# Routing a mixture of experts in parts during the attention ahead of it

### What does this kernel compute?

```python
h = tok(x); h = concat([cls_tok, h], axis=1)             # 64 x 37 x 128
h = h + attn(layernorm(h))
#   scores = einsum('bld,hd,bsd->bhls', q, mixing, k) + bias of the key
#   probs = softmax(scores / 4); ctx = probs @ v;  ctx @ Wd.T + bd
xt = layernorm(h)
#   c1 = softmax over the two best of xt @ g1             # 8 groups
#   c2 = softmax over the two best of xt @ g2[group]      # 8 experts a group
#   y = relu(xt @ W1[g,e] + b1) @ W2[g,e] + b2
h = h + sum(c1 * c2 * y)
```

### Which lines change?

The 19 tiles go in four batches (4, 5, 5 and 5 tiles). A tile becomes rows as soon as its last pair is through attention: one matmul of `hT` with `to_rows`, which holds the centering matrix beside the centered router weights, gives centered rows and logits, and ScalarE scales them. `h_tok` is no longer written there; `biases` turns `hT` by a matmul with the identity into the same accumulation as `b2`. Routing is a generator of six parts, one part after each attention step; GpSimd sends two scatters after a step. Attention's tokens, q, k and probabilities and one of three row buffers lie where the last 22 experts' weights will lie, so these are loaded later, 16 of them at the end of attention, six after batch 1 is scattered. The pages are filled in the first eight pairs instead of the second half. The logits and the projection use other places in PSUM.

By the schedule, rows are made in steps 5, 7, 9, 10, 12, 17 to 21, 23, 27 to 31 and 36 to 38, the routings begin at steps 11, 21, 30 and 39, and attention ends with step 34.

```diff
-BATCHES = (0, 5, 12, TILES)
-LARGEST = 7
-LATE = 8
+BATCHES = (0, 4, 9, 14, TILES)
+LARGEST = 5
+RINGS = 3
+LATE = 22
+LATE_RING = 6
+PARTS = 6
...
+        last_pair = [min(-(-(i + 1) * P // PT), PAIRS) - 1 for i in range(TILES)]
+        row_step, route_step, held = [], [], set()
+        for b, (i0, i1) in enumerate(batches):
+            for i in range(i0, i1):
+                step = max(last_pair[i] + 4, row_step[-1] + 1 if row_step else 0)
+                while step in held:
+                    step += 1
+                row_step.append(step)
+            route_step.append(max(row_step[-1] + 1, route_step[-1] + PARTS if route_step else 0))
+            held |= {route_step[b] + k for k in (3, 4, 5)}
+        all_steps = route_step[-1] + PARTS
...
# GpSimd
+            sending = []
+            for p in range(2, all_steps + 1):
+                if p < PAIRS:
+                    attend(p, p % 2, p, PAIRS)
+                for b in routed(p + 1, 0):
+                    prepare(b)
+                for b in routed(p, PARTS):
+                    sending.append(send(b))
+                if sending and next(sending[0], sending) is sending:
+                    sending.pop(0)
...
# ScalarE
+            def row(i):
...
+                act.wait_ge(S["row_mm"], i + 1)
+                s.activation(row_square, bank[7][:, 0:P], ACT.Square, accum_out=row_sum[:, q]).then_inc(S["row_squared"], 1)
...
+                s.activation(row_log[:, q], row_sum[:, q], ACT.Ln, bias=eps[:, :], scale=1.0 / D).then_inc(S["row_logged"], 1)
...
+                s.activation(row_rstd[:, q], row_log[:, q], ACT.Exp, scale=-0.5).then_inc(S["rstd_done"], 1)
...
+                s.activation(logits[:, i], bank[7][:, P:P + NG + EXPERTS], ACT.Copy, scale=row_rstd[:, q]
+                             ).then_inc(S["logit_done"], 1)
...
+                s.activation(rows4[b % RINGS][:, i - batches[b][0], :, 0:D],
+                             bank[7][:, 0:P].unsqueeze(1).to_broadcast([P, PICKS, D]), ACT.Copy, scale=row_rstd[:, q]
+                             ).then_inc(S["xn_rowed"], 1)
...
# TensorE
+            for p in range(all_steps):
+                if p < PAIRS + 3:
+                    attend(p)
+                for i in rows_at(p):
+                    row(i)
+                for b in routed(p, 3):
+                    totals(b)
+                for b in routed(p, 4):
+                    ranks(b)
...
# TensorE, biases
-                t.matmul(bank[2 + r][:, 0:D], cT[:, r], b2[:, :], start=True, stop=True).then_inc(S["b2_mm"], 1)
-            steps(pe, TILES, 0, biases)
+                t.matmul(bank[2 + r][:, 0:D], hT[:, i * P:(i + 1) * P], ident[:, :], start=True, stop=False)
+                t.matmul(bank[2 + r][:, 0:D], cT[:, r], b2[:, :], start=False, stop=True).then_inc(S["b2_mm"], 1)
+            for i in range(TILES):
+                biases(i, i % 2, i, TILES)
...
# VectorE
+            routing = None
+            for p in range(all_steps):
+                if p < PAIRS + 3:
+                    attend(p, p % 2, p, PAIRS)
+                for b in routed(p, 0):
+                    routing = route(b, *batches[b])
+                if routing:
+                    next(routing, None)
```

More of the change, by code:

```diff
@@ L95, in build @@
 def build(nc, patches, small, w_dram, b2_dram, out):
[L96 to L97 removed]
+    assert HALVES <= 2 * P and HALVES % FILLS == 0 and QUAD * 2 == GROUP and GROUPS_OF_IMAGES % 2 == 0
     assert LARGEST == max(b - a for a, b in zip(BATCHES, BATCHES[1:])) and LARGEST * EXPERTS <= 512
+    assert LARGEST * PICKS * ROW <= LATE_RING * W_COLS and LATE % 2 == 0 and LATE_RING % 2 == 0
     with ExitStack() as ctx:
@@ L154, in at, with in_late @@
             return a
-        xnT = at([P, T + SPARE])
-        qT = at([P, T + SPARE])
-        kT = at([P, T])
+        late_words = [(EXPERTS - LATE) * W_COLS]
+        def in_late(n):
+            late_words[0] += n
+            assert late_words[0] <= (EXPERTS - LATE_RING) * W_COLS
+            return w[:, late_words[0] - n:late_words[0]]
+        xnT = in_late(T + SPARE)
+        qT = in_late(T + SPARE)
+        kT = in_late(T)
         bias_words = SPLITS * GT
         x_sb = w[:, bias_words:bias_words + K_CHUNKS * GP * GROUPS_OF_IMAGES].rearrange("p (g c n) -> p g c n", c=K_CHUNKS, n=GP)
[L163 to L168, removed]
         bias_parts = w[0:HEADS, 0:bias_words].bitcast(BF16).rearrange("p (r s t) -> p r s t", r=2, s=SPLITS)
@@ L175, in build @@
         v_diag = at([P, 2, 2, HEADS // 2, 2, DH1])
-        e_sb = at([P, 2, HEADS, WIDE])
         top = at([P, 2, HEADS])
         inv_total = at([P, 2, HEADS])
-        used_b = used[0]
+        e_sb = in_late(2 * HEADS * WIDE).rearrange("p (r h s) -> p r h s", r=2, h=HEADS)
+        attention_words = used[0]
         pT = sb("pT", [P, 2, HEADS // 2, 2, TOK])
@@ L189, in build @@
         h_tok = at([P, TILES, D])
+        c_all = at([P, TILES, EXPERTS])
+        used[0] = max(used[0], attention_words)
         logits = at([P, TILES, NG + EXPERTS])
-        c_all = at([P, TILES, EXPERTS])
         oh1 = [at([P, TILES, NG]) for _ in range(2)]
@@ L196, in build @@
         tile_expert = at([1, 2 * P], I32)
-        page_end = at([P, 3, EXPERTS])
+        page_end = at([P, len(BATCHES) - 1, EXPERTS])
         used_c = used[0]
         rows4 = [at([P, LARGEST, PICKS, ROW]),
-                 w[:, (EXPERTS - LATE) * W_COLS:(EXPERTS - LATE) * W_COLS + LARGEST * PICKS * ROW].rearrange(
+                 w[:, (EXPERTS - LATE_RING) * W_COLS:(EXPERTS - LATE_RING) * W_COLS + LARGEST * PICKS * ROW].rearrange(
                      "p (i k c) -> p i k c", k=PICKS, c=ROW)]
[L204 to L211, removed]
+        used_embed = used[0]
+        rows4.append(at([P, LARGEST, PICKS, ROW]))
+        used_prod = used[0]
         prod = at([P, LARGEST, NG, NE])
@@ L215, in build @@
         tmp_i = at([P, LARGEST, 2, NE])
+        spot = at([P, LARGEST, EXPERTS])
+        used_start = used[0]
         seen = at([P, EXPERTS, LARGEST], BF16)
@@ L232, in build @@
         later = at([P, EXPERTS])
-        spot = at([P, LARGEST, EXPERTS])
-        cmp = at([P, 2, 3, EXPERTS])
         page_col = at([P, 2])
         page_expert = at([1, 2 * P], I32)
+        row_square = at([P, P])
+        row_sum = at([P, 2])
+        row_log = at([P, 2])
+        row_rstd = at([P, 2])
+        used[0] = used_embed
+        squares = at([P, GT])
+        spread = at([P, 2, GT])
+        inv = at([P, 2, GT])
+        cb_f = at([HEADS, 2, GT])
+        cb_r = at([HEADS, GT])
+        cb_m = at([HEADS, GT])
+        assert used[0] <= used_start
         used[0] = used_c
@@ L243, in build @@
         y_sb = at([P, RING, D])
-        used[0] = free_after_routing
+        used_expert = used[0]
+        used[0] = used_prod
+        cmp = at([P, 2, len(BATCHES) - 1, EXPERTS])
+        used[0] = max(used_expert, used_start)
         c_now = at([P, 2, 2, EXPERTS])
@@ L327, in sent, with batch_of, rows_at, routed @@
         def sent(b):
-            return sum(batches[k][1] - batches[k][0] for k in range(b % 2, b + 1, 2)) * PICKS
+            return sum(batches[k][1] - batches[k][0] for k in range(b % RINGS, b + 1, RINGS)) * PICKS
+        last_pair = [min(-(-(i + 1) * P // PT), PAIRS) - 1 for i in range(TILES)]
[9 more added lines that the diff above has]
+        all_steps = route_step[-1] + PARTS
+        def batch_of(i):
+            return [b for b, (i0, i1) in enumerate(batches) if i0 <= i < i1][0]
+        def rows_at(step):
+            return [i for i in range(TILES) if row_step[i] == step]
+        def routed(step, part):
+            return [b for b in range(len(batches)) if route_step[b] + part == step]
         block = ctx.enter_context(nc.Block())
@@ L390, in _ @@
                     load_bias(p // QUAD + 2)
[L391 to L394, removed]
+                if p < 2 * FILLS and p % 2 == 1:
+                    fill_pages(p // 2)
+                if 2 * FILLS < p <= 2 * FILLS + late:
+                    load_w(p - 2 * FILLS - 1)
+            sp.wait_ge(S["km_done"], PAIRS)
+            sp.wait_ge(S["v_mm"], PAIRS + 1)
+            sp.wait_ge(S["probs_turned"], PAIRS + 1)
+            for p in range(late, PAIRS - LATE_RING // 2):
+                load_w(p)
             sp.wait_ge(dispatched[1], 16 * sent(1))
-            for p in range(late, PAIRS):
+            for p in range(PAIRS - LATE_RING // 2, PAIRS):
                 load_w(p)
-            for b in (len(batches) - 2, len(batches) - 1):
-                sp.wait_ge(dispatched[b % 2], 16 * sent(b))
+            for b in range(len(batches) - RINGS, len(batches)):
+                sp.wait_ge(dispatched[b % RINGS], 16 * sent(b))
             sp.wait_ge(S["tiles_known"], 1)
@@ L512, in _, with prepare, send @@
             split(GROUPS_OF_IMAGES - 1, (GROUPS_OF_IMAGES - 1) % 2, GROUPS_OF_IMAGES - 1, GROUPS_OF_IMAGES)
[L513 to L525, removed]
-                i0, i1 = batches[b]
-                if b >= 2:
```

(153 more changed lines are left out.)

41 lines of the change are left out of this document (19 added, 22 removed).

### What did one profiled run look like?

The page is one execution under the profiler, slowest core; times in us unless marked ns, Lnnn a source line. Parts: engine busy times, 40 slices in busy tenths (PEclk is TensorE's granted clock), DMA queues, the critical chain, the costliest instruction groups (busy, mean ns, idle before and its releaser), DMA issues.

```text
span 469.0 us, 11774 instructions
## 1 busy us (share of the span) xinstructions
PE 329.2 (70%) x4130; PEld 232.4 (50%) x4130; DVE 294.5 (63%) x911; ACT 205.4 (44%) x777; POOL 266.2 (57%) x308
## 2 busy tenths in 40 slices
PE   2999879999996424224110676999999999999000
PEld 2666547777764202102100343777777777777000
DVE  0000146666763698698698212799989999898181
ACT  1344545555642404105100331677777777777100
POOL 5076684444530004754777774477777777777451
PEclk9999999999997555555555555899999999999655
DMA  8900008777999800110114412333333333331391
GB/s 311 350 8 5 2 6 339 226 213 182 284 197 258 181 0 24 52 40 29 51 46 124 158 51 57 73 92 88 84 99 95 100 94 95 94 85 27 109 361 48
DMA packets 48212, 55.56 MB, mean 118 GB/s; under 512 B 8125, under 2 KB 37922, under 8 KB 48160
## 3 DMA queue, kind: packets, MB, share of 16 engines
q1 hardware_dynamic: 39664, 43.86, 33.9%
q0 software_dynamic: 5824, 9.80, 6.4%
q10 hardware_dynamic: 2672, 1.21, 0.9%
HBM read 36.67 MB, written 20.25 MB: 121 GB/s over the span
## 4 chain that ended last, share of the span: by engine, by line
PE 49%; DVE 18%; POOL 14%; issue 8%; DMA 4%; ACT 3%; SPq 0%; DVEq 0%; POOLq 0%; ACTq 0%
PE bank L872 9%; POOL x_dram L538 6%; PE bank L884 6%; PE bank L714 6%; POOL y_dram L547 4%; PE bank L865 4%; PE bank L762 3%; DMA arena<-y_dram 3%; PE bank L814 3%; PE bank L770 3%; PE bank L784 3%; PE bank L798 3%; PE bank L792 3%; DVE arena L1126 2%; PE bank L776 1%
## 5 line engine op out<-in xcount | busy, mean ns | idle before, releaser
L547 POOL DMA_INDIRECT y_dram<-arena x106 | 108.5, 1024 | 42.0 <-issue 31.0
L1126 DVE COPY arena<-w 128x514 f32 x212 | 90.0, 466 | 14.1 <-PE bank L884 9.3
L675 ACT ACTIVATE arena<-bank,arena 128x64 f32<-128x64 f32 x318 | 76.8, 312 | 42.2 <-PE bank L872 41.9
L872 PE MATMUL bank<-arena 128*64 128x64 f32 x1696 | 73.7, 230 | 0.4 <-DVE arena L1130 0.3
L872 PEld LDWEIGHTS bank<-arena 128*64 128x64 f32 x1696 | 58.9, 139 | 14.7 <-DVE arena L1130 4.1
L538 POOL DMA_INDIRECT x_dram<-arena x48 | 47.4, 988 | 31.9 <-DVE arena L1074 17.6
L884 PE MATMUL bank<-arena 128*64 128x128 f32 x848 | 65.1, 275 | 0.3 <-ACT arena L675 0.3
L498 POOL TENSOR_TENSOR arena<-arena,wp 128x592 f32<-128x592 f32 x32 | 38.1, 1194 | 34.9 <-PE bank L776 34.8
L884 PEld LDWEIGHTS bank<-arena 128*64 128x64 f32 x848 | 45.1, 138 | 0.6 <-ACT arena L675 0.6
L685 ACT ACTIVATE arena<-bank,arena 128x128 f32<-128x128 f32 x106 | 40.0, 378 | 0.8 <-PE bank L884 0.6
L538 POOL DMA_INDIRECT x_dram<-w,arena x28 | 28.1, 1004 | 16.7 <-DVE arena L1074 8.8
(11 more groups left out here) (169 smaller groups left out, 594.2 us busy)
## 6 DMA issues: line engine op xcount, KB each, us to landing
w<-w_in SPq DMA_DIRECT2D x32, 514.0 KB, 5.5
w<-patches_in SPq DMA_DIRECT2D x8, 864.0 KB, 4.9
x_dram<-fill SPq DMA_DIRECT2D x4, 1722.5 KB, 16.2
arena<-x_dram SPq DMA_DIRECT2D x106, 65.0 KB
arena<-y_dram SPq DMA_DIRECT2D x18, 256.0 KB, 4.4
y_dram<-arena POOLq DMA_INDIRECT x106, 2.4
out<-arena ACTq DMA_DIRECT2D x18, 64.0 KB, 4.3
x_dram<-arena POOLq DMA_INDIRECT x48, 2.3
```

The lines of the kernel that those rows point to most:

```text
L547: g.indirect_dma_start(y_dram, bass.IndirectOffsetOnAxis(xg[:, slot, D:D + 1].bitcast(I32), 0), y_sb[:, slot], None, bounds_check=PICKED - ...
L675: last = s.activation(hidT[:, k % 2, half, x * HALF:(x + 1) * HALF], bank[2 + k % 2][:, col:col + HALF], ACT.Relu, bias=w_now[:, k % 3, x, ...
L872: last = t.matmul(out_[c * HALF:(c + 1) * HALF, col:col + HALF], w_now[:, k % 3, x, half * P + c * HALF:half * P + (c + 1) * HALF], xgT[:, ...
L1126: v.tensor_copy(w_now[:, j % 3, x], w[:, ds(e[x] * W_COLS, W_COLS)])
```

### How long did it take before?

| what | before |
|---|---|
| median time | 468.64 us |
| the profiled execution, its time | 470.85 us |
| its span | 469.0 us |
| busy PE / DVE / ACT / POOL | 70% / 63% / 44% / 57% |
| 40 to 165 us: PE, DVE, ACT, POOL busy; clock | 108.50, 66.17, 62.27, 54.72 us; 0.93 |
| 165 to 180 us: the same | 2.63, 13.69, 0.72, 0.00 us; 0.50 |
| 250 to 270 us: the same | 9.11, 9.30, 3.93, 15.58 us; 0.50 |
| 270 to 440 us: the same | 157.37, 132.50, 110.64, 122.65 us; 0.91 |

### What did the forecast say?

VectorE's routing would stretch attention from 154 to near 210 us; rows (9 us) and the last routing (20 us) put slots near 246 us. Then the bias loop binds, experts 4 to 5 us later: 473 us, range 456 to 488 us.

### Did it help?

Slower: a run takes 1.5% more time than it did.

The changed kernel takes 475.49 us (474.97 to 476.85, four runs) against 468.63 us before: 1.015 times as long, with an interval of 1.0128 to 1.0172. Its profiled execution took 476.85 us, with a span of 474.9 us.

A forecast was written before the change was run, and what follows sets the result against it.

The forecast's parts named there:

- The mechanism: In attention, routing parts of about 3.2 us exceed VectorE's 0.65 us of room per pair, adding about 41 us.
- 57 us: In attention, routing parts about 41 us, pairs with two scatters about 9 us, and 7 us for a possible clock fall.
- The term for the scatters: In attention, pairs carrying two scatters on GpSimd beside key mixing add about 9 us.
- the terms 41, 9, 7 and 6: In attention, us added by routing parts, scatters, a possible fall of TensorE's clock, and rows on ScalarE.
- The forecast for the loop over the start values: In the bias loop, turning hT makes it 2.3 us a tile at clock 0.5, 44 us for 19 tiles.
- two cases: At the experts' start: near 300 us with the loop at clock 0.5, near 288 us if it rises.
- the slower case: In the bias loop, the clock stays at 0.5 and the experts start near 300 us, against 290 us before.
- The other side: For the whole kernel, a faster time than before; chance 0.37.
- The strongest way to a faster kernel: Clock full through attention and risen in the bias loop: slots near 239 us, experts near 279 us, time 458 us.

### Why was the prediction right?

**The main cause.** The experts wait for a loop over 19 tiles that computes their start values, and the change put a matmul into the serial part of it. The period rose from 1.55 to 2.28 us, 13.9 us in all, more than the 7.0 us by which the last slots came earlier. With that matmul left out the kernel took 464.4 us, 0.989 of the kernel before; with it kept but issued while ScalarE copies, 465.24 us, 0.990. So this one place decides the sign: the change is 1.5% slower with it and 1% faster without.

**Attention pays for the routing.** The prediction said that VectorE has only 0.65 us of room in a pair of 2.55 us, so parts of some 3.2 us would stretch the pairs, by 41 us for three routings; scatters on GpSimd would add 9 us, and a fall of TensorE's clock in these pairs 7 us. The mechanism was right for the parts: VectorE goes from a part to the next pair without any wait, and the eight pairs with the second routing took 44.2 us where they took 24.9 us without routings, so that this routing cost 19.3 us, nearly all of its 19 to 20 us on VectorE. With routings and scatters put behind attention, its last addition to `hT` came at 175.6 us instead of 211.3 us: all this together cost 35.7 us, not 57 us. The term for the scatters was wrong: pairs with two scatters and a row took 3.22 and 3.53 us, pairs with a row alone 3.20 and 3.52 us. The clock did fall, from a mean of 0.98 in attention before (62 to 150 us) to 0.82, but no run tells its price from that of the parts.

**Attention's other costs.** I gave rows 6 us and the loads of the key biases nothing. The run without routings in attention shows 26.0 us over the kernel before: 11.4 us in the pairs with rows, 11.9 us in two pairs around a wait for key biases, and the rest not told apart. What I missed is that four fills of 1.7 MB, issued within the first eight pairs, delay the loads of the key biases by up to 14 us on the chain. In the changed kernel this cost less than it looks: with the fills issued farther apart the ratio to the kernel before fell from 1.015 to 1.0071 and the span by 1.9 us, since a routing part covered most of the wait. So the sum came out by luck: 57 us against 35.7 us, 21 us too much, and 6 us against 26.0 us, 20 us too little, nearly cancel, and attention was stretched by 61.7 us where the terms 41, 9, 7 and 6 add up to 63 us.

**The slots.** The last slots (the places of the last batch's tokens) were forecast near 246 us and came at 242.8 us, on the sum above.

**The loop at the end.** The forecast for the loop over the start values, with the turning of `hT` in its serial chain, was 2.3 us a tile, 44 us in all and 10 us ahead of it, at a clock of 0.5. It measured 2.28 us a tile, 44.1 us from 252.1 to 296.2 us, and 9.3 us from the slots to its first operation. The scatters, which bound before, were out by 271.7 us, as the prediction had it. This step was right in mechanism and size. The time of 473 us was a mean of two cases, experts near 300 us with the clock at 0.5 and near 288 us with it risen. The clock stayed at 0.50 throughout, so the slower case came about, with the first of their matmuls at 298.1 us (292.6 us before).

**The other side.** The strongest way to a faster kernel, 458 us, needed the full clock through attention and in the loop. Attention's mean was 0.82, the loop's 0.50. A faster kernel came another way, which the prediction did not name: by the place of the new matmul in the loop, at a clock of 0.50.

### What carries over to other kernels?

Work moved into a stage that another engine paces is free only up to the idle time per step of the engine that gets it: here 0.65 us, against parts of some 3 us, so three quarters of what the tail saved came back in attention (35.7 of 46.7 us, measured by putting all routing behind attention). When a long wait goes away, look at what was finishing just behind it: the loop over the start values ended within a microsecond of the scatters, so a longer loop was bound to show, and the place of one matmul, in front of or behind a wait, alone made 2.5% of the time (0.990 against 1.015 of the kernel before). A stall seen on the chain is not its price: of 7.07 us of waiting for the key biases 2 to 3 us were to be had in that pair, because the next engine was busy anyway. And a sum that comes out does not show that its terms are right: most terms for attention were far off here, and the total was not.

### What did the runs show of the hardware that was not expected?

TensorE's clock stayed at its lower level, 1.2 GHz, through a loop that looks full. In the run with the matmul ahead of the wait the loop kept TensorE busy for 29.68 of 30.50 us, all at 0.50; in the expert stage behind it the clock rose to 0.96 between 292 and 294 us, as the busy time by stretch shows:

```profile
288.00:290.00 2.00, 2.00 (x29) 1.66 (x29) 1.34 (x6) 0.90 (x4) 0.00 (x0) 0.50 0.00 0
290.00:292.00 2.00, 2.00 (x25) 1.45 (x25) 1.07 (x4) 0.91 (x4) 0.17 (x1) 0.50 0.00 0
292.00:294.00 2.00, 2.00 (x36) 1.54 (x33) 1.38 (x5) 1.44 (x7) 0.93 (x2) 0.96 0.05 14
```

The instructions of the two stages differ, and no run told why the clock rose in one and not in the other. The Trainium skill, in "TensorE: Matmul & The Clock Gate", section "The HAM clock gate", has the clock follow how busy TensorE has been. By the busy time that the profile gives, this loop does not agree. The case with the clock risen in the loop, experts near 288 us, to which the prediction gave weight, did not come about in the changed kernel or in any of the four variants run of it: in all of them the loop ran at 0.50.

Small VectorE operations on two tiles of SBUF can be held up by GpSimd's key mixing. The same groups by line and shape, in the changed kernel, where routing runs beside key mixing (busy us and mean ns after the bar):

```profile
L1056 DVE TENSOR_TENSOR arena<-arena 128x320 f32<-128x320 f32 x6 | 4.4, 738 | 0.2
...
L1034 DVE TENSOR_TENSOR arena<-arena 128x40 f32<-128x40 f32 x6 | 3.0, 496 | 0.2
```

and in the run with all routing behind attention, where GpSimd only scatters:

```profile
L1056 DVE TENSOR_TENSOR arena<-arena 128x320 f32<-128x320 f32 x6 | 3.0, 492 | 0.2
...
L1034 DVE TENSOR_TENSOR arena<-arena 128x40 f32<-128x40 f32 x6 | 1.2, 200 | 0.2
```

Of the operations at L1091, one took 1.17 us instead of 0.16 us and ended at 117.06 us, beside a key mixing from 115.84 to 117.03 us. One operation of 0.20 us took 1.93 us, from 149.42 us on, and ended within 0.1 us of a key mixing that had begun at 150.07 us. Over the six groups of this kind that grew most the difference is 6.8 us of VectorE's time. The Trainium skill, in "SBUF — State Buffer", section "Who interferes with whom" and the one on the two sides of SBUF, has VectorE and GpSimd exclude each other for a whole instruction when VectorE reads two inputs from SBUF and GpSimd reads SBUF too; these rows agree, though they do not show what held that one operation in its first 0.65 us. Attention's own operations, which read PSUM, kept their 0.47 us beside key mixing.
